# Row maximum and subtraction of attention scores: four PSUM banks at once in place of two halves

**Trace summary.** How to read it: one execution, slowest core, us unless ns; L and a number is a source line. 1 busy time by engine, 2 the same in 40 slices (tenths; PEclk the granted TensorE clock), 3 DMA queues, 4 the chain that set the end, 5 groups by cost and what they waited for, 6 DMA issues and landing times.

```text
span 895.6 us, 27886 instructions
## 1 busy us (share of the span) xinstructions
PE 802.7 (90%) x7923; PEld 657.4 (73%) x7924; DVE 541.3 (60%) x1890; ACT 462.0 (52%) x1443; POOL 563.6 (63%) x582
## 2 busy tenths in 40 slices
PE   4999899999999985899999999999999999817686
PEld 3777777777777763788888888888888888616564
DVE  3577677877877777444544454454454454536766
ACT  3778688788788762233343334334334334323432
POOL 0057777777777777777777767777777777730000
PEclk9999899999999996999999999999999999959988
DMA  5368688853333335666666666666664466359996
GB/s 154 111 186 221 209 220 244 236 155 118 121 124 114 110 109 161 201 195 202 201 199 205 200 199 204 202 206 201 204 190 103 119 209 196 115 207 423 421 422 274
DMA packets 98663, 176.68 MB, mean 197 GB/s; under 512 B 18496, under 2 KB 75200, under 8 KB 92992
## 3 DMA queue, kind: packets, MB, share of 16 engines
q1 hardware_dynamic: 66368, 100.57, 36.8%
q0 software_dynamic: 27648, 71.42, 23.2%
q10 hardware_dynamic: 4608, 4.20, 1.4%
HBM read 95.11 MB, written 85.45 MB: 202 GB/s over the span
## 4 chain that ended last, share of the span: by engine, by line
PE 58%; DVE 15%; issue 10%; DMA 8%; ACT 6%; SPq 1%; DVEq 1%; POOL 0%; ACTq 0%; POOLq 0%
PE ps L684 16%; PE ps L660 15%; PE ps L646 9%; DMA WGU<-results 5%; PE ps L673 4%; DVE X L1321 2%; PE ps L714 2%; DVE small L1017 2%; DMA wide<-dispatch 2%; ACT wide L772 2%; PE ps L531 1%; DVE SM L1024 1%; PE ps L508 1%; ACT wide L763 1%; PE ps L447 1%
## 5 line engine op out<-in xcount | busy, mean ns | idle before, releaser
L957 POOL DMA_INDIRECT results<-eo,attnT x320 | 316.8, 990 | 101.5 <-issue 85.5
L942 POOL DMA_INDIRECT dispatch<-H,small x256 | 246.2, 962 | 129.2 <-issue 120.9
L1246 DVE COPY PT<-ps 128x512 f32<-128x512 f32 x160 | 110.6, 691 | 98.0 <-PE ps L660 90.8
L684 PE MATMUL ps<-WD,SM 64*128 x640 | 161.1, 392 | 2.8 <-ACT eo L887 2.8
L660 PE MATMUL ps<-WGU,PT 128*128 x1280 | 158.3, 277 | 0.9 <-DVE SM L1278 0.8
L660 PEld LDWEIGHTS ps<-WGU,PT 128*128 128x128 f32 x1280 | 150.4, 193 | 2.8 <-issue 2.4
L879 ACT COPY SM<-ps 64x256 f32<-64x256 f32 x160 | 58.6, 366 | 171.0 <-PE ps L684 170.2
L684 PEld LDWEIGHTS ps<-WD,SM 64*128 64x128 f32 x640 | 114.4, 188 | 33.0 <-issue 18.7
L1278 DVE TENSOR_TENSOR SM<-SM,ps 128x128 f32<-128x128 f32 x160 | 46.0, 288 | 110.1 <-ACT SM L872 82.1
L887 ACT COPY eo<-ps 128x512 f32<-128x512 f32 x160 | 94.1, 588 | 5.5 <-DMA results<-eo,attnT 3.2
L646 PE MATMUL ps<-ident,wide 128*128 128x128 f32 x640 | 90.3, 284 | 6.6 <-DVE PT L1246 4.5
(11 more groups left out here) (194 smaller groups left out, 1292.2 us busy)
## 6 DMA issues: line engine op xcount, KB each, us to landing
wide<-dispatch SPq DMA_DIRECT2D x320, 129.2 KB
WGU<-results SPq DMA_DIRECT2D x32, 1024.0 KB, 15.2
WGU<-in_wgu_dram SPq DMA_DIRECT2D x8, 1024.0 KB
dispatch<-padding SPq DMA_DIRECT2D x41, 129.2 KB
results<-eo,attnT POOLq DMA_INDIRECT x320
X<-in_x_dram SPq DMA_DIRECT2D x32, 128.0 KB
WD<-in_wd_dram SPq DMA_DIRECT2D x8, 512.0 KB
dispatch<-H,small POOLq DMA_INDIRECT x256
```

Source lines behind the costliest of these rows:

```text
L684: n = pe.matmul(ps[:, 6 + v, t * D:(t + 1) * D], hTs[:, v, t, :], WD[0:I, expert(u + v, t), :], start=True, stop=True)
L942: pool.indirect_dma_start(dispatch, bass.IndirectOffsetOnAxis(posi[:, r, k:k + 1], 0), rows16[:, r, 0:HALVES], None).then_inc(dispatched[r ...
L957: pool.indirect_dma_start(results, bass.IndirectOffsetOnAxis(result_at[:, u, t:t + 1], 0), eo[:, u % NP, t, :], None, bounds_check=TOKENS ...
L1246: dve.tensor_copy(xTs[:, u % 2, :, :, :], ps[:, u % 2, :].rearrange("p (t k r) -> p t k r", t=2, k=KC)).then_inc(xT_ready, 1)
```

**Starting point.**

- time, median of 3: 897.05 us (893.66 to 900.46)
- profiled execution, time and span: 897.55 us, 895.6 us
- row maxima of the first stage: 64, first at 18.2 us, last at 323.7 us
- busy in 200 to 300 us: PE, DVE, ACT, POOL: 95.91, 78.54, 82.76, 75.93 us
- granted TensorE clock in 200 to 300 us: 1.00 of full speed
- busy in 400 to 500 us: PE, DVE, ACT, POOL: 99.73, 49.20, 38.77, 74.99 us

**Reference program.**

```python
x = x + _L0_xattn_ref(_layernorm(x), ctx_512, Wq, Wkv_expand, Wout)
x = x + _L0_ffn_ref(_layernorm(x), router_w, gate_up_proj, down_proj, ...)
# in the attention:
scores = jnp.einsum('bhqd,bhkd->bhqk', qh, kh) * inv_sqrt_d
scores = jnp.where(causal, scores, jnp.finfo(scores.dtype).min)
attn = jax.nn.softmax(scores, axis=-1)
out = jnp.einsum('bhqk,bhkd->bhqd', attn, vh)
# in the feed-forward part:
probs = softmax(h @ router_w.T); top_vals, top_idx = lax.top_k(probs, 8)
# sum over the chosen experts of weight * down(silu(gate) * up), plus the shared expert
```

**Patch.** The row maximum and the subtraction of a block are one operation each over all four banks (1024 elements per partition) in place of two each over two banks (512). The semaphores of both count one per block in place of two. The transposes of the next block's xh, which waited for the first half's subtraction, wait for the whole one; the waits of the Q projection, of the output projection and of the exponentials, for both halves of a block, keep their meaning, that of the Q projection being covered by that of the transposes.

```diff
             def transpose_xh(i):
                     if not early(i, 1):
-                        pe.wait_ge(sm_ready, i * 2 - 1)
+                        pe.wait_ge(sm_ready, i)
...
             def project_q(i):
                     pe.wait_ge(xhT_ready, i + 1)
-                    pe.wait_ge(sm_ready, i * 2)
...
             def project_out(i):
-                    pe.wait_ge(sm_ready, min(i * 2 + 4, NB * 2) if isinstance(i, int) else i * 2 + 4)
+                    pe.wait_ge(sm_ready, min(i + 2, NB) if isinstance(i, int) else i + 2)
...
             def exponentials(i):
-                    act.wait_ge(sm_ready, i * 2 + 2)
+                    act.wait_ge(sm_ready, i + 1)
...
-            def row_max(i, h):
-                if there(i):
-                    banks = slice(2 * h, 2 * h + 2)
+            def row_max(i):
+                if there(i):
                     dve.wait_ge(s_made, i + 1)
-                    dve.tensor_reduce(mxr[:, banks, :], S_ps[:, banks, :, :], AX.X, ALU.max).then_inc(mx_ready, 1)
-
-            def subtract_max(i, h):
-                if there(i):
-                    banks = slice(2 * h, 2 * h + 2)
-                    dve.wait_ge(mx_ready, i * 2 + (h + 1))
+                    dve.tensor_reduce(mxr, S_ps, AX.X, ALU.max).then_inc(mx_ready, 1)
+
+            def subtract_max(i):
+                if there(i):
+                    dve.wait_ge(mx_ready, i + 1)
                     dve.wait_ge(pt_made, i * 2)
-                    dve.tensor_tensor(SM[:, banks, :, :], S_ps[:, banks, :, :],
-                                      mxr[:, banks, :].unsqueeze(3).broadcast_to([P, 2, 4, SEQ]),
+                    dve.tensor_tensor(SM[:, :, :, :], S_ps, mxr.unsqueeze(3).broadcast_to([P, 4, 4, SEQ]),
                                       ALU.subtract).then_inc(sm_ready, 1)
...
-                for h in range(2):
-                    row_max(i, h)
-                    subtract_max(i, h)
+                row_max(i)
+                subtract_max(i)
```

More of the change, by code:

```diff
@@ L607, in step @@
                 if isinstance(i, int) and i == NB:
-                    pe.wait_ge(sm_ready, NB * 2)
+                    pe.wait_ge(sm_ready, NB)
                     pe.wait_ge(tab_step, 4)
```

**After the run.** New time over old: 1.0406, so slower.

The kernel after takes 933.6 us, median of 4 runs (931.43 to 936.1), against 897.35 us for the kernel before. The ratio is 1.0406, with a 95% interval of 1.0359 to 1.0453: slower by 36 us. The profiled execution has a span of 932.2 us.

What follows compares the result with a forecast made beforehand. The prediction took a ring of waits across engines, no single engine, to bound the first stage: 31 x 1.06 = 33 us more, less 3 us from GpSimd's backlog, so 30 us more, 927 us, range 912 to 939.

Steps and rivals of the forecast that it cites:

- The ring: First stage: waits among TensorE, ScalarE and VectorE pace a block at about 9.7 us, without slack for 1.06 us more.
- The two wide operations: First stage, row maximum and subtraction: about 1.23 us each, 2.45 together, so the transposes start 1.06 us later per block.
- VectorE's saving: First stage: two fixed costs removed, VectorE saves 0.27 us per block, where it waits for ScalarE's gate anyhow.
- the way to 888 us: Rival, first stage: hidden slack or the second subtraction's end sets the block, 9 us faster; faster by over 1% given 0.04.
- The backlog of GpSimd: GpSimd's queued scatters, 10.1 us per block, shrink with 10.8 us blocks, giving back perhaps 3 us at the second stage's start.
- The clock: TensorE, idle over 1 us more per block, may get a lower clock at times; only the range's upper part covers it.

**Why the prediction was right, and where it was short.**

**The cause.** The transposes of the next block's xh share PSUM bank 0 with the scores, and with the change they wait for the whole subtraction in place of its first half. The transposes start a ring of waits that sets the pace of the first stage: transposes, ScalarE's copies and the gate, the routing on VectorE, the next row maximum. The start of the maximum to the start of the transposes went from 1.45 to 2.70 us in the blocks compared, and the usual block from 9.6 to 9.8 us to 10.83. With that wait alone changed, and every operation of VectorE as before, the kernel took 943.0 us. With the merged operations kept and the transposes put into bank 4, where they need not wait for the scores, it took 905.22, against 898.16 for the kernel before beside it. The late release of the bank is the main cause of the 36 us; the merged operations as such are not. The 7 us that stay come with a usual block 0.1 us longer and with five blocks at a granted clock of 0.85, where the K projection now waits for the subtraction.

**The ring (right).** The forecast said that nothing else in the ring would take up the delay. From the copy of xh to the start of the routing it is 3.98 us in both traces (216.84 to 220.82 after), and from there to the next maximum 3.8 before (202.08 to 205.87) and 3.7 after (209.99 to 213.70). From the transposes to that copy it is 0.47 before (207.32 to 207.79) and 0.44 after. Of the 1.25 us that came in at the transposes, 1.15 came out at each block.

**The two wide operations (right, a little short).** Estimated at 1.23 us each, from 0.42 us for 256 elements and 0.69 for 512, they take 1.21 to 1.22 (maximum) and 1.23 (subtraction). That is 1.08 us more ahead of the transposes. The delay was forecast at 1.06 and is 1.25 in the blocks compared: the rest is gaps. The subtraction starts 0.12 us after the maximum ends (0.03 before), and the transposes 0.14 us after the subtraction ends (0.06 before). The usual block grew by 1.15 us (9.68 to 10.83), so 31 blocks by 36 us, where 33 was forecast. With the blocks at the low clock the mean grew by 1.25 (9.81 to 11.06), about the 38.6 us by which the last row maximum is later.

**VectorE's saving (right that it does not count).** The forecast was 0.27 us less per block, lost in a wait. VectorE is busy 7.3 us less in all (534.0 after 541.3), which is 0.23 us per block; from the start of the first maximum to the end of the last subtraction it is only 0.16 us less (2.56 after 2.72), as the second wide operation starts 0.12 us after the first has ended, and the halves follow each other within 0.04. The saving is spent in the wait for ScalarE's gate, which grew from 28.8 to 64.9 us over 26 blocks. That the 0.27 us per block would set the time, the way to 888 us, did not happen in any run.

**The backlog of GpSimd (the size right, the reason not shown).** The forecast took 3 us off, as longer blocks let GpSimd catch up with its scatters before the second stage. Before, the scatters ended 25 us after the second stage's first transposes, and GpSimd went straight on to the first results at 376.98 us. After, they ended 16 us after them, at 406.65, and the first results began at 413.34, after 6.69 us with nothing to do. So the backlog did shrink. The second stage gives back 2.4 us, where 3 was estimated: its result copies are 38.95 us later at the first, 36.8 by the one at 428.03 us before, and 36.4 at the last. That this comes from the shorter backlog was not tried.

**The clock (named, not in the sum).** The forecast left the lower clock to the upper part of the range. In the profiles, the seven blocks at the low clock, from the eighth on, cost the kernel after 9.4 us more than usual blocks, and one block of 14.16 us cost the kernel before 4.5. So the clock is about 5 us of the 38.6 by which the first stage is longer. With matmuls added in the idle time, the clock was 1.00 in place of 0.94 from 200 to 300 us, the time 924.42 us in place of 933.6, and the last row maximum started at 351.68 in place of 360.93; under 2 us of that come from a usual block 0.07 us shorter. The Trainium skill, TensorE: Matmul & The Clock Gate, "HAM oscillation — how this bites in real kernels", describes a kernel whose clock falls in every round of a loop because TensorE waits for a DMA in each. The trace agrees in part: the clock falls again and again, with 2.08 us for matmuls that take 1.16 in the block before, but in seven of the last 24 blocks, though TensorE stands idle for 0.91 to 1.46 us in every one.

So of the measured 36.3 us, the forecast had 30, and 933.6 us lies within its range of 912 to 939. The terms that were too small are the delay per block (1.06 us, measured 1.15 in the pace and 1.25 at the transposes), and the clock, which stood at nothing and cost about 5 us. What is not settled is the 0.14 us between the subtraction and the transposes: it was 0.06 with equal idle time in the kernel where the wait alone was changed, and 0.06 with the added matmuls. Which blocks fall to the low clock, and why not all, is open too: idle time ahead of the transposes of 0.48 to 0.85 us went with no such block among the last 27 with the row maximum alone merged, while idle time of 0.4 to 0.9 us ahead of the K projection went with five of them with the transposes in bank 4.

**What to carry to other kernels.**

Before two operations are merged, ask what waits for the first of them. Here the merge saves 0.23 us per block of an engine that had idle time, and holds a PSUM bank over 1 us longer, in a ring that every block goes through. If the merged form is wanted, move the tile that waits into another bank first. A half-empty bank is no free space while its other half is being read: the Trainium skill, PSUM — Partial Sum Buffer, "PSUM bank collisions raise a hardware error", says that two engines must not be on one bank within the same group of 32 partitions at once, whichever bytes they touch. No run here shows that; the experiment that moved the tile used bank 4, which VectorE does not read in the first stage.

**What the runs showed of the hardware.**

TensorE's granted clock can fall though it is busy most of the time. With 0.91 to 1.46 us of idle time ahead of the transposes in blocks of 10.83 us it was 0.94 from 200 to 300 us, and with 1.05 us of matmuls put into that idle time it was 1.00. A block with the low clock took 11.65 to 13.20 us in place of 10.83. And a merged kernel with added, useless work was 9 us faster than the same kernel without it.

The length of the idle time alone does not tell where the clock falls. With 0.48 to 0.85 us ahead of the transposes (the row maximum alone merged) it was 1.00 over each of the last 27 blocks, with TensorE busy for 89.20 us from 200 to 300 us; with 0.4 to 0.9 us ahead of the K projection (the transposes in bank 4) it was 0.85 over five blocks, with TensorE busy for 91.59 us from 200 to 300 us. The kernel before, busy for 95.91 us in that stretch, had its one such block at about 95 us, shortly after a stop of TensorE of 1.73 us.
